# Four gates before their products and sums at the end, two matrix chains moved at the start

**Trace summary.** How to read it: one execution, slowest core, us unless ns; L and a number is a source line. 1 busy time by engine, 2 the same in 40 slices (tenths; PEclk the granted TensorE clock), 3 DMA queues, 4 the chain that set the end, 5 groups by cost and what they waited for, 6 DMA issues and landing times.

```text
span 3118.3 us, 54910 instructions; the slowest of 8 cores (3083.4 to 3118.3 us)
## 1 busy us (share of the span) xinstructions
PE 3001.6 (96%) x17696; PEld 1411.7 (45%) x17696; DVE 1743.0 (56%) x2506; ACT 1443.0 (46%) x2140; POOL 519.8 (17%) x656
## 2 busy tenths in 40 slices
PE   7998999999999999999999999999999999999997
PEld 3443444444444444444444444444444444444443
DVE  5455644386554674556745566546655466444753
ACT  3434444446444554446544465445553456444430
POOL 1000103310123002130032200311003210113001
PEclk9889999999999999999999999999999999999999
DMA  9858698465585656756566566665568564665534
GB/s 203 188 146 194 193 239 222 160 241 203 188 229 162 228 162 201 201 193 216 169 198 200 184 219 178 209 181 195 191 197 215 165 215 163 175 203 171 196 125 157
DMA packets 273313, 598.21 MB, mean 192 GB/s; under 512 B 145040, under 2 KB 145040, under 8 KB 255888
## 3 DMA queue, kind: packets, MB, share of 16 engines
q1 hardware_dynamic: 227792, 445.77, 45.4%
q0 software_dynamic: 45248, 148.93, 17.9%
HBM read 520.16 MB, written 70.25 MB: 189 GB/s over the span
## 4 chain that ended last, share of the span: by engine, by line
PE 82%; issue 4%; DMA 4%; DVE 4%; ACT 4%; SPq 1%; POOL 0%; DVEq 0%; ACTq 0%; POOLq 0%
PE psB L476 19%; PE psA L419 17%; PE psB L489 14%; PE psA L489 14%; PE psA L606 7%; PE psB L451 4%; PE psA L557 2%; PE psA L576 2%; DMA WA<-wqT_s 1%; DMA WA<-wvT_s 1%; ACT PT L828 1%; PE psA L587 1%; DVE PT L1088 1%; SPq L1247 1%; PE psA L401 1%
## 5 line engine op out<-in xcount | busy, mean ns | idle before, releaser
L476 PE MATMUL psB<-WD,HID 128*128 128x512 f16 x2704 | 635.5, 381 | 10.6 <-DVE GB L1046 8.9
L1088 DVE TENSOR_TENSOR PT<-PT,EB 128x1024 bf16<-128x1024 bf16 x248 | 201.1, 819 | 542.0 <-ACT PT L797 541.6
L419 PE MATMUL psA<-WA,XN 128*128 128x512 f16 x1984 | 442.4, 384 | 22.9 <-DMA WA<-wvT_s 12.6
L476 PEld LDWEIGHTS psB<-WD,HID 128*128 128x128 f16 x2704 | 250.0, 98 | 293.1 <-issue 18.1
L419 PEld LDWEIGHTS psA<-WA,XN 128*128 128x128 f16 x1984 | 194.6, 99 | 267.6 <-issue 48.9
L797 ACT ACTIVATE PT<-psA 128x1024 bf16<-128x1024 f32 x248 | 240.3, 1021 | 139.1 <-PE psA L557 139.0
L728 ACT ACTIVATE SQ<-psA 128x512 f32<-128x512 f32 x256 | 152.7, 597 | 251.6 <-PE psA L419 236.2
L1487 POOL TENSOR_TENSOR GB<-GB,SBS 128x512 f32<-128x512 f32 x112 | 130.7, 1167 | 791.2 <-DVE GB L1046 789.7
L966 DVE TENSOR_REDUCE STAT<-SQ 128x8 f32<-128x512 f32 x256 | 174.9, 684 | 112.3 <-ACT SQ L728 104.3
L606 PE MATMUL psA<-WA,AOF 128*128 128x512 bf16 x1024 | 233.7, 382 | 3.9 <-ACT AOF L803 3.9
L419 PE MATMUL psA<-XS,XN 128*128 128x512 f16 x896 | 198.0, 379 | 0.0
(11 more groups left out here) (199 smaller groups left out, 4800.3 us busy)
## 6 DMA issues: line engine op xcount, KB each, us to landing
WD<-wdT_s SPq DMA_DIRECT2D x328, 256.0 KB, 3.5
WS<-guT_s SPq DMA_DIRECT2D x56, 896.0 KB, 4.7
QF<-guT_s SPq DMA_DIRECT2D x56, 896.0 KB, 5.5
KV<-guT_s SPq DMA_DIRECT2D x56, 896.0 KB, 4.9
XE<-x POOLq DMA_DIRECT2D x128, 256.0 KB, 5.9
out<-XE POOLq DMA_DIRECT2D x128, 256.0 KB, 3.6
XE<-x POOLq DMA_DIRECT2D x60, 512.0 KB, 6.5
WA<-woT_s SPq DMA_DIRECT2D x30, 1024.0 KB, 5.8
```

Source lines behind the costliest of these rows:

```text
L419: i = t.matmul(bank(tc), XN[u][:, 512 * dc + 128 * tc:512 * dc + 128 * tc + 128], w[:, 512 * dc:512 * dc + 512], start=(dc == 0), stop=(dc ...
L476: i = t.matmul(bank(4 + tc), hid_at(hc, u, tc), wh_at(sp, e)[:, o:o + 512], start=(hc == 0), stop=(hc == HCN - 1))
L1088: v.tensor_tensor(PT[:, o:o + 1024], PT[:, o:o + 1024], EB[:, o:o + 1024], ALU.mult).then_inc(em_done, 1)
```

**Starting point.**

| what | value |
|---|---|
| time, median of 3 runs (lowest to highest) | 3116.83 us (3107.78 to 3127.3) |
| profiled execution, its own time / span of its slowest core (core 2) | 3119.8 / 3118.3 us |
| spans of the 8 cores | 3083.4 to 3118.3 us |
| granted clock, cores 2 and 3 / cores 4 to 7 | 0.983 to 0.985 / 0.994 |
| TensorE busy | 3001.6 us (96%) |
| VectorE, ScalarE, GpSimd busy | 1743.0, 1443.0, 519.8 us |
| last pair's down units, TensorE: stretch | 3006.6 to 3104.3 us |

**Computes.**

```python
xn = layernorm(x)                                   # x: (32, 2048, 1024) f32
q, k = l2norm(xn @ Wq.T), l2norm(xn @ Wk.T)         # 16 heads of 64
v = xn @ Wv.T
s = softmax(q @ k.T + alibi, window 128) @ v @ Wo.T # attention
h = silu(xn @ wg.T) * (xn @ wu.T)                   # int weights / 127, hidden 3072
g = silu(h @ wd.T)
out = x + s * g
```

**Modification.** For the last pair, VectorE issues the four gate products of a pass first and then, tile by tile, the product with the attention output and the sum; pass 3 keeps its order. The x rows of the last pair get sixteen places in place of four (the later twelve in TM, EB and XS), are loaded in three groups of four once those tiles are no longer used, and no load waits for a store any more. In the first pair, two raw halves move from behind the first half of the second tile's q projection to ahead of that projection. The tanh buffer of the raw halves moves within XS, a wait on the gate products ahead of a weight load is dropped, and four of the second pair's layer norm steps are spread over later raw halves.

```diff
-RAW_FIRST, RAW_PROJ = 8, 2
+RAW_FIRST, RAW_MID = 8, 2
+RAW_PROJ = {"q": (0, 2), "k": (2, 2), "v": (2, 2)}
-RAW_STAT, RAW_ROOT, RAW_AP = (53, 54, 55, 55, 76, 77, 80, 81), (58, 84), (59, 88)
+RAW_STAT, RAW_ROOT, RAW_AP = (53, 54, 55, 55, 76, 77, 80, 81), (58, 84), (59, 63, 66, 67, 88, 89, 90, 91)
-        THR = XS[:, 3584:5632].bitcast(F32)
+        THR = XS[:, 4096:6144].bitcast(F32)
+        def last_xe(n):
+            if n < 4:
+                return xe_at(n)
+            return (TM, EB, XS[:, 0:4096])[n // 4 - 1][:, 1024 * (n % 4):1024 * (n % 4) + 1024].bitcast(F32)
...
                             if g == 1:
-                                fill(RAW_PROJ)
+                                fill(RAW_PROJ[kind][eh])
...
                     for qb in range(TCN):
                         attend(g, qb, fill, RAW_FILL[g] if sp == 0 else FILL[qb])
+                    if g == 0:
+                        fill(RAW_MID)
...
+            def finish(ps, tc):
+                u, dh = divmod(ps, 2)
+                a_n = 8 * LAST + 4 * u + tc
+                v.wait_ge(yg_done, ep_n(LAST, ps, tc))
+                v.wait_ge(s_ev, 2 * a_n + dh + 1)
+                v.tensor_tensor(gb_at(tc), gb_at(tc), sbs(a_n, dh), ALU.mult).then_inc(lg_done, 1)
+                if ps == 0:
+                    v.wait_ge(xe_ld[tc], 16 * (4 * LAST + 1))
+                else:
+                    v.wait_ge(xq_ld[ps - 1], 64)
+                v.wait_ge(lg_done, 4 * ps + tc + 1)
+                xe = last_xe(4 * ps + tc)
+                v.tensor_tensor(xe, gb_at(tc), xe, ALU.add).then_inc(lx_done, 1)
...
                 v.scalar_tensor_tensor(gb_at(tc), gb_at(tc), 1.0, bank(4 + tc), ALU.add, ALU.mult
                                        ).then_inc(yg_done, 1)
-                if sp == LAST:
-                    u, dh = divmod(ps, 2)
-                    a_n = 8 * sp + 4 * u + tc
-                    v.wait_ge(yg_done, e)
-                    v.wait_ge(s_ev, 2 * a_n + dh + 1)
-                    v.tensor_tensor(gb_at(tc), gb_at(tc), sbs(a_n, dh), ALU.mult).then_inc(lg_done, 1)
-                    v.wait_ge(xe_ld[tc], 16 * (4 * sp + ps + 1))
-                    v.wait_ge(lg_done, 4 * ps + tc + 1)
-                    v.tensor_tensor(xe_at(tc), gb_at(tc), xe_at(tc), ALU.add).then_inc(lx_done, 1)
+                if sp == LAST and ps == 3:
+                    finish(ps, tc)
+                elif sp == LAST and tc == 3:
+                    for k in range(TCN):
+                        finish(ps, k)
...
                 if sp == 1:
                     s.wait_ge(gu_st[1], 16 * RAW_ALL[1])
-                    s.wait_ge(gt_done, 2 * HCN)
...
+                if last:
+                    for k in range(3):
+                        if k == 0:
+                            gp.wait_ge(at_done, 4 * NSUB)
+                        elif k == 1:
+                            gp.wait_ge(em_done, 2 * len(QK_N))
+                        gp.wait_ge(m6_done, NGRP * (LAST - 1) + 8 * (k + 1))
+                        for n in range(4 * k + 4, 4 * k + 8):
+                            gp.dma_start(last_xe(n), quarter(x_in, LAST, n)).then_inc(xq_ld[k], 16)
...
-                    if 1 <= n < 13:
+                    if 1 <= n < 13 and not last:
                         gp.wait_ge(out_st[(n - 1) % 4], 16 * (4 * sp + (n - 1) // 4 + 1))
                         load_xe(sp, n + 3)
```

More of the change, by code:

```diff
@@ L348, in build_nc @@
         out_st = [mk(f"out_st{i}") for i in range(4)]
+        xq_ld = [mk(f"xq_ld{i}") for i in range(3)]
         wa_ld = [mk(f"wa_ld{i}") for i in range(3)]
@@ L743, in norms @@
                     if g == 1 and at in (4, 8):
-                        fill(RAW_PROJ)
+                        fill(RAW_PROJ[kind][at // 4 - 1])
             def v_evict(g, fill):
@@ L755, in v_evict @@
                     if g == 1:
-                        fill(RAW_PROJ)
+                        fill(RAW_PROJ["v"][eh])
             def raw_half(n):
@@ L771, in raw_half @@
                         second_root(half)
-                    if RAW_AP[half] <= n < RAW_AP[half] + 4:
-                        second_apply(4 * half + n - RAW_AP[half])
+                for at in range(8):
+                    if RAW_AP[at] == n:
+                        second_apply(at)
             def down_unit(sp, n):
@@ L1191, in dve_program @@
                     if g == 1:
-                        fill(2 * RAW_PROJ)
+                        fill(sum(RAW_PROJ["v"]))
                     if 1 < sp < LAST:
@@ L1494, in tail @@
                     gp.wait_ge(lx_done, n + 1)
-                gp.dma_start(quarter(out, sp, n), xe_at(n)).then_inc(out_st[n % 4], 16)
+                gp.dma_start(quarter(out, sp, n), last_xe(n) if sp == LAST else xe_at(n)
+                             ).then_inc(out_st[n % 4], 16)
             gp.wait_ge(x0_ld[3], 16)
```

**Forecast.** The prediction took TensorE to bound the kernel where the change acts. Its terms, 8.9 + 2.7 us at the end and 2.9 us at the start, sum to 14.5 us, of which it kept 13: 3104 us, range 3092 to 3117.

**After the run.** The kernel now needs 0.78% less time.

The changed kernel takes 3087.41 us (median of 20 runs, lowest 3081.0), the kernel before 3120.52 us in as many runs on the same chip (lowest 3098.11). The ratio is 0.9922, with a 95% interval of 0.9901 to 0.9942: faster by 24 us, between 18 and 31. (Runs in which one die was held back are left out of the ratio; the medians of all runs contain them.)

The account below looks back on a forecast made before the run.

Parts of the forecast that it names:

- The end: Last pair's down products: gates first removes 8.9 us of TensorE waits at two pass boundaries, plus 2.7 us of slow matmuls.
- The sixteen places: x rows of the last pair: loads and their waits leave the GpSimd queue, TensorE never waited for them, worth nothing.
- The two raw halves: First pair, second tile: they fill TensorE's wait for the query weights, and everything behind moves up 2.9 us.
- The wait for the value weights: First pair: the 9.2 us wait stays, since that load stands behind transposes that move up too.
- The failed step: Second pair's four layer norm steps, spread over later raw halves: the prediction gave them no term and no size.
- The dropped wait on the gate products: Ahead of a weight load: frees nothing, since stores ahead of it in the same queue wait longer.
- The danger: Last products: twelve early x loads meet gate and up weights, TensorE waits some 1.5 us per group, 3121 us; no own chance.

**Why the prediction was right in its main step and short in its sum.**

The forecast was 3104 us against 3116.83, a ratio of 0.996; measured was 0.9922, 24 us faster (18 to 31). The direction was right, and the gain, forecast as 13 us, was about half of the measured one. The ratio times the 3116.83 us gives 3092.5, at the low edge of the range of 3092 to 3117; the median of the changed kernel, 3087.41, lies below it. The main cause of the outcome is the order on VectorE at the end, the gate products of all four tiles first: 12.4 us on average (from the last hidden product to the end 108.9 to 110.5 us before, 97.3 to 97.4 after), and with that order alone put back it is 109.0 to 111.4 us again.

- **The end, forecast 8.9 us of waits and 2.7 us of slow matmuls: right.** The waits fell from 8.9 to 0.5 us, and matmuls stayed at 0.217 to 0.218 us. On the profiled core the end fell from 108.9 to 97.4 us, 11.5 for the forecast 11.6; over eight cores it is 12.4.
- **The sixteen places are worth nothing: right.** With four places and the gates first the end took 97.3 to 97.7 us. VectorE then waited 6.1 us for rows of x, and TensorE's waits stayed as they were (0.5 us for the gate product).
- **The two raw halves (chains of 8 matmuls on freshly cast weights, 3.5 us together) give back the wait for the query weights, 2.9 us: near in size where the forecast was made, less on another chip.** In the measured pair of kernels the k projection, the first point behind the move, began 3.1 us earlier on undisturbed cores (208.6 to 205.5 us). The route was not as simple: the wait was 3.4 us on average and had slow matmuls behind it, which the forecast left out (8.4 to 9.6 us in place of 7.07 on four of six cores), so the fit of the number is in part luck. On a chip with a lower granted clock, taking the move back made the second pair begin 2.7 us later, but the k projection only 0.8 us; the rest were mostly longer waits for the value weights. There the q projection, now without raw halves between its two parts, met a fall of the clock of its own on 10 of 16 cores, which cost 0.3 to 2.3 us.
- **The wait for the value weights stays: not settled.** It stood on 4 of 6 undisturbed cores before, on 3 of 8 after, which makes 3.5 us in the mean. Over all eight traces it stood on 14 of 24 cores without the move and on 17 of 40 with it. That is a tendency at most.
- **The failed step: the four layer norm steps were not priced at all.** The prediction summed three terms for the start and the end, and put the spread of these steps over later raw halves at nothing without a word. Before, those steps of 1.2 us each, in successive raw halves, held back ScalarE's copy of the attention output; TensorE waited 2.4 to 2.6 us for it on all eight cores, and on one of them then needed 5.1 us for 15 matmuls in place of 3.4. With the four steps put back into successive raw halves, the wait came back on all eight cores, and the stretch to the second pair grew from about 117.2 us to 119.3 to 121.0: a term of 2.2 to 3.8 us that was missing. Between the two kernels of the forecast the same stretch fell by 3.8 us, from 121.0 to 117.2. The wait could be read in the trace of before.
- **The dropped wait on the gate products frees nothing:** not run by itself. After the change TensorE still waited 3.2 to 4.4 us for the second pair's k weights on seven of eight cores, against 2.3 to 4.5 before, so no gain of it shows. The move of the tanh buffer was not run by itself either.
- **The danger, early loads of x against the last products' weights: did not come.** While the last gate and up products ran, from 2815 us on, TensorE waited for no load on any of the eight cores of the changed kernel.

The rest is not the change's alone. The start gained 11.1 us on undisturbed cores: 3.1 by the k projection, 3.5 at the wait for the value weights and 4.5 behind it. Experiments show 2.2 to 3.8 us of the last for the spread and, on a slower chip, 0.8 us of the first for the move; the 3.5 us are not shown to come from the change, and on the slower chip the changed start brought 5.5 us in all. On the way through the pairs 3.8 us were given back: TensorE's waits for weights between 375 and 3060 us rose from 6.2 us a core (six undisturbed cores) to 11.0 (eight), to 15.4 in the profile with four places and to 13.2 with the old order, though the kernels on the slower chip had 6.8 to 7.4 whatever their start. That all cores in step load the shared weights at once could make such a rise; it was not tried, and against it speaks that cores 2 and 3 of the kernel before, some 18 us out of step with the rest, waited 11.8 and 14.8 us. The cause stays open. And 19.8 us from mean spans against 24 measured leaves some 4 us, perhaps of how often a pair of cores runs at a clock of 0.81 for a while. Of the fifteen runs of the changed kernel that the ratio uses, three have a pair of cores with a mean clock of 0.986 to 0.988 and took 3095.7 to 3106.0 us; the other twelve took 3081.0 to 3090.2 us. For the kernel before, whose fourteen shortest runs took 3098.1 to 3133.2 us, the clocks of the single runs are not on record, so this is not shown.

**What to carry to other kernels.**

When one engine frees a bank with the first of several steps, issue that first step for all banks that end together, and leave the rest for later: the bank's next user asks at the pace of the step before, here 0.87 us against 2.3. Price a stall of TensorE by the wait and the slow matmuls behind it: 2.6 us of waiting for ScalarE cost 4 us here. And go through a diff edit by edit: the steps moved on an engine that is more than half idle (ScalarE, 46% busy) decided when a copy on TensorE's path ran.

**What the runs showed of the hardware.**

- After waits of 2.0 to 9.5 us TensorE often, not always, ran at the 1.2 GHz level: granted clock 0.50, weight loads 0.43 us apart in place of 0.22. The loss read in the rows was 1.3 to 2.9 us a stall (32 matmuls in 8.4 to 10.0 us in place of 7.07). By the Trainium skill, page "TensorE: Matmul & The Clock Gate", section "What's actually happening", the half rate is the default state and activity releases it; the rows here agree in that it follows a pause, but of two cores of one run, with the spread undone, that both waited 2.38 us, one then took 5.30 us for 16 matmuls and the other 3.61.
- The granted clock also fell where TensorE had had no pause above 0.4 us for over 10 us: to 0.81 in the q projection on a chip whose mean granted clock was 0.96. There cores 0 and 1, 2 and 3, or 4 and 5 fell together, within 0.3 us.
- Two cores of one die (2 and 3 in one profile, 4 and 5 in another) ran at 0.81 for 160 us of the first 254 while the other two cores of the same die had 0.97 to 1.00. These cores began the second tile 22 and 13 us later than the others, more than any part of the change gives.
